# A graph network's second attention layer: its four heads beside its weight products, and the last layer's aggregation ahead of its product

## What was changed

The first product of the layer of four heads, the heads and the first units of the second product are interleaved on TensorE by a list of steps; each head starts when its two tiles are out. The heads now have target nodes on partitions for scores and exponents, divide by the sum of weights before a transpose, and make their outputs in one pass of unsplit values. ELU is spread over ACT, POOL, DVE, ACT and DVE. The low part of every weight block on POOL is made in three instructions in place of one, in the whole kernel. In the last layer the node values are scaled, split and aggregated ahead of the product, in place of the transposes, and the result is stored in three pieces.

```diff
-            def units_2():
-                keep_warm(W_U, 4)
-                pe.wait_ge(S("rz_ready"), H2 // 2)
-                seen = 0
-                for n, (kt, cb) in enumerate(unit_order(CT2, BY2)):
-                    if kt // 2 >= seen:
-                        pe.wait_ge(S("gt_ready"), kt // 2 + 1)
-                        seen = kt // 2 + 1
-                    unit(G2B, n, 3, CT2, BY2)
...
+                row, tr, warm_bank, fin = one_head_banks(a)
+                keep_warm(W_AL1, warm_bank)
+                pe.wait_ge(S("al_ready"), a // 2 + 2)
+                score_rows(0, row, 0).then_inc(S("rows_mm"), 1)
+                keep_warm(W_PT, warm_bank)
+                exp_transposes(n, 0, tr)
...
+            def heads_4(order):
+                seen = [0]
+                def product(j):
+                    m = j // 2
+                    def free(t):
+                        e = 2 * m + t
+                        if e >= 3:
+                            pe.wait_ge(S("unit_al"), e - 2)
+                    wide(G2A + j, j % 2, lambda t: g2a_bank(2 * m + t), hT[1], ("lnL", 6) if j < 2 else None,
+                         free=free if j % 2 == 0 else None)
+                def rows(m):
+                    pe.wait_ge(S("head_al"), m + 1)
+                    if m:
+                        pe.wait_ge(S("head_lr"), m)
+                    score_rows(m, 3, 0).then_inc(S("head_row"), 1)
+                def trans(m):
+                    pe.wait_ge(S("head_scaled"), m + 1)
+                    if m:
+                        pe.wait_ge(S("head_pT"), m)
+                    for st in range(NT):
+                        for dt in range(NT):
+                            i = pe.transpose(ps[:, 4, st * N + dt * P:st * N + (dt + 1) * P],
+                                             pN[:, m % 2, dt, st * P:(st + 1) * P], identity)
+                    i.then_inc(S("head_tr"), 1)
+                def outputs(m):
+                    pe.wait_ge(S("head_pT"), m + 1)
+                    for half in range(2):
+                        if m:
+                            pe.wait_ge(S("gt_ready"), 2 * (m - 1) + half + 1)
+                        for k in range(2):
+                            c0 = m * C2W + (2 * half + k) * P
+                            for st in range(NT):
+                                i = pe.matmul(ps[:, half, k * N:(k + 1) * N], hG[:, st, c0:c0 + P], pG[:, m % 2, st, :],
+                                              start=st == 0, stop=st == NT - 1)
+                        i.then_inc(S("out_mm"), 1)
+                def units(j):
+                    if j == 0:
+                        pe.wait_ge(S("unit_al"), 2 * H2)
+                    for n in range(UPB * j, UPB * (j + 1)):
+                        kt = unit_order(CT2, BY2)[n][0]
+                        if kt // 2 >= seen[0]:
+                            pe.wait_ge(S("gt_ready"), kt // 2 + 1)
+                            seen[0] = kt // 2 + 1
+                        unit(G2B, n, 3, CT2, BY2)
+                for step in order.split():
+                    {"A": product, "r": rows, "t": trans, "o": outputs, "u": units}[step[0]](int(step[1]))
...
-            for j in range(8):
-                if j >= 4 and j % 2 == 0:
-                    pe.wait_ge(S("gh_free"), j - 2)
-                wide(G2A + j, j % 2, g2a_bank(j // 2 * 2), hT[1], ("lnL", 6) if j < 2 else None)
-            pe.wait_ge(S("zsel_ready"), 1)
-            attention_T(2, H2, 2, 2, P, 4, (0, 0, 0, 0),
-                        "d2 f0 d3 f0 s0 f0 s1 o0 z0 s2 o1 s3 o2 z1 o3")
-            units_2()
+            heads_4("A0 A1 A2 r0 A3 A4 t0 r1 A5 o0 A6 t1 r2 A7 o1 u0 t2 r3 u1 o2 t3 u2 o3 u3 u4 u5 u6 u7")
             attention_1(3)
-            transposes(3)
+            keep_warm(W_LN, 3)
+            for half in range(2):
+                for t in range(NT):
+                    pe.wait_ge(S("node_lo"), 2 * t + half + 1)
+                for kt in range(3 * half, 3 * half + 3):
+                    n = 0
+                    for st in range(NT):
+                        for h in (hH, hL):
+                            m = pe.matmul(ps[:, kt // 2, kt % 2 * N:(kt % 2 + 1) * N], h[:, st, kt * P:(kt + 1) * P],
+                                          cntS[:, st, :], start=n == 0, stop=n == 3)
+                            n += 1
+                    if kt % 2:
+                        m.then_inc(S("lnT"), 1)
...
-            pe.wait_ge(S("gh_lo"), 3)
-            for dt in range(NT):
-                for fc in range(2):
-                    for st in range(NT):
-                        c = cntS[:, st, dt * P:(dt + 1) * P]
-                        for k, h in enumerate((hH, hL)):
-                            m = pe.matmul(ps[:, 4 + 2 * dt + fc, 0:384], c, h[:, st, fc * 384:fc * 384 + 384],
...
+            def heads_4(order):
+                def store(e):
+                    piece_wait(act, G2A, NAT_G2A, e, None)
+                    act.copy(hG[:, e % 2, e // 2 * 512:e // 2 * 512 + 512], ps[:, g2a_bank(e), :]).then_inc(S("gh_hi"), 1)
+                def small(m):
+                    act.wait_ge(S("head_row"), m + 1)
+                    if m >= 2:
+                        act.wait_ge(S("head_lr"), m - 1)
+                    act.activation(r2[:, m % 2, :], ps[:, 3, 0:N], ACT.Copy, scale=SLOPE).then_inc(S("head_r02"), 1)
+                def exps(m):
+                    act.wait_ge(S("head_lr"), m + 1)
+                    act.wait_ge(S("c2_ready"), 5 + m)
+                    for dt in range(NT):
+                        w = ps[:, 2, dt * N:(dt + 1) * N]
+                        i = act.activation(w, w, ACT.Exp, bias=c2[:, dt, m:m + 1])
+                    i.then_inc(S("head_ex"), 1)
+                def scale(m):
+                    act.wait_ge(S("head_p"), m + 1)
+                    for dt in range(NT):
+                        w = pN[:, m % 2, dt, :]
+                        i = act.activation(w, w, ACT.Copy, scale=zG[:, dt, m:m + 1])
+                    i.then_inc(S("head_scaled"), 1)
+                def evict(m):
+                    act.wait_ge(S("head_tr"), m + 1)
+                    if m >= 2:
+                        act.wait_ge(S("out_mm"), 2 * (m - 1))
+                    act.copy(pG[:, m % 2, :, :].rearrange("p s n -> p (s n)"), ps[:, 4, :]).then_inc(S("head_pT"), 1)
+                def elu_exp(p):
+                    act.wait_ge(S("out_mm"), p + 1)
                     if p >= 2:
...
+                        act.wait_ge(S("elu_g"), p - 1)
+                    for k in range(2):
+                        i = act.activation(ex[:, p % 2, k, :], ps[:, p % 2, k * N:(k + 1) * N], ACT.Exp,
+                                           bias=bcol[:, 32 + 2 * p + k:33 + 2 * p + k])
+                    i.then_inc(S("elu_ex"), 1)
+                def elu_hi(p):
+                    act.wait_ge(S("elu_g"), p + 1)
+                    act.copy(gTH[:, 2 * p:2 * p + 2, :].rearrange("p k n -> p (k n)"), ps[:, p % 2, :])\
+                       .then_inc(S("elu_hi"), 1)
...
-            tiles_natural(G2A, NAT_G2A, 8)
-            attention_T(H2, False, P, 32, (0, 0, 0, 0), G2B,
-                        "r0 r1 e0 r2 e1 c0 c1 r3 e2 c2 e3 c3 z0 b0 b1 b2 b3 z1 b4 b5 W3 b6 b7 W4 W5")
-            load_att2(ins["att22"], CT2 // 2)
+            heads_4("W0 H0 H1 W1 W2 R0 H2 X0 H3 W3 S0 W4 V0 R1 H4 X1 H5 W5 S1 e0 e1 h0 h1 W6 V1 R2 H6 X2 H7 W7 S2 e2 e3 "
+                    "h2 h3 W8 V2 R3 X3 W9 S3 e4 e5 V3 h4 h5 W10 e6 e7 h6 h7")
...
+            for t in range(NT):
+                for half in range(2):
+                    cs = slice(half * 384, half * 384 + 384)
+                    act.wait_ge(S("node_h"), 2 * t + half + 1)
+                    act.activation(hH[:, t, cs], hnat1[:, t, cs], ACT.Relu).then_inc(S("node_hi"), 1)
...
-                pool.tensor_tensor(wL[:, i % SPL, :], wraw[:, i % RAW, :], f(wH[:, i % SPL, :]), ALU.subtract)\
-                    .then_inc(S("w_lo"), 1)
+                for v in range(3):
+                    cs = slice(v * (BLK // 3), (v + 1) * (BLK // 3))
+                    m = pool.tensor_tensor(wL[:, i % SPL, cs], wraw[:, i % RAW, cs], f(wH[:, i % SPL, cs]), ALU.subtract)
+                m.then_inc(S("w_lo"), 1)
...
+            def elu_low(p):
+                pool.wait_ge(S("elu_ex"), p + 1)
+                w = ex[:, p % 2, :, :].rearrange("p k n -> p (k n)")
+                pool.tensor_scalar(w, w, 1.0, -1.0, ALU.min, ALU.add).then_inc(S("elu_t"), 1)
...
+            for step in "L0 L1 L2 L3 L4 L5 t0 t1 L6 L7 t2 t3 L8 L9 t4 t5 L10 t6 t7".split():
...
+            def heads_4(order):
+                def scores(e):
                     dve.wait_ge(S("gh_hi"), tiles[0] + 1)
                     tiles[0] += 1
...
+                    if e:
+                        dve.wait_ge(S("unit_al"), e)
+                    dve.wait_ge(S("mx_step"), mxs[0])
                     for v in range(2):
...
```

(249 more changed lines are left out.)

195 lines of the change are left out of this document (37 added, 158 removed).

## What the kernel has to compute

```python
x = x + _L0_gnn_ref(relu(layernorm(x)), ...)      # relational, gated
x = x + _L1_gnn_ref(relu(layernorm(x)), ...)      # attention, 8 heads of 96, then 1 head of 768
x = x + _L2_gnn_ref(relu(layernorm(x)), ...)      # attention, 4 heads of 512, then 1 head of 768
x = x + _L3_gnn_ref(relu(layernorm(x)), ...)      # graph convolution

# one attention layer (self loops added in L2)
h = (x @ W).reshape(N, H, C)
al_s = einsum('nhc,hc->nh', h, a_src); al_d = einsum('nhc,hc->nh', h, a_dst)
e = leaky_relu(al_s[src] + al_d[dst], 0.2)
ex = exp(e - segment_max(e, dst)[dst])
alpha = ex / (segment_sum(ex, dst)[dst] + 1e-16)
out = segment_sum(h[src] * alpha, dst) + bias     # then elu, and a second such layer with W2

# the graph convolution
h = x @ W
out = segment_sum(h[row] * (dinv[row] * dinv[col]), col) + b
```

## Baseline

| | before |
|---|---|
| measured, median | 767.68 us |
| profiled execution | 765.17 us, span 763.3 us |
| PE, weight loads busy | 706.3 us (93%), 591.2 us (77%) |
| DVE, ACT, POOL busy | 511.2, 442.9, 478.4 us |
| PE busy, 640 to 660, 660 to 680, 680 to 700, 700 to 710 us | 17.96, 18.64, 18.44, 8.28 us |
| DVE busy in the same stretches | 13.34, 15.86, 19.62, 2.76 us |
| granted TensorE clock, the same stretches | 1.00, 1.00, 1.00, 0.83 |

### One profiled run, no edit

One profiled execution on the slowest core, in us unless ns is written; L12 is line 12 of the kernel. 1 busy time (PEld: TensorE's weight loads), 2 busy tenths in 40 slices (PEclk: granted clock), 3 DMA queues, 4 the chain that ended last, 5 costly groups with the idle time before them and its releaser, 6 DMA issues.

```text
span 763.3 us, 12432 instructions
## 1 busy us (share of the span) xinstructions
PE 706.3 (93%) x4387; PEld 591.2 (77%) x4387; DVE 511.2 (67%) x862; ACT 442.9 (58%) x601; POOL 478.4 (63%) x268
## 2 busy tenths in 40 slices
PE   6999999989999999999889999897969999899996
PEld 3558889857777789899677777796859778698866
DVE  7982275399999943126499999735496644788363
ACT  3952453698888845445798888644343245363421
POOL 0003685689999967983899999957313258338820
PEclk9999999999999999999999999998989999999999
DMA  8031453261133024653333211346310435102301
GB/s 341 28 125 42 132 199 125 77 173 43 43 82 120 5 67 151 210 195 104 106 82 70 56 41 41 121 135 223 142 42 29 162 148 181 70 1 97 111 21 42
DMA packets 19455, 79.76 MB, mean 104 GB/s; under 512 B 3536, under 2 KB 3920, under 8 KB 19152
## 3 DMA queue, kind: packets, MB, share of 16 engines
q1 hardware_dynamic: 18832, 75.45, 30.6%
q10 hardware_dynamic: 576, 3.67, 1.2%
HBM read 65.74 MB, written 0.79 MB: 87 GB/s over the span
## 4 chain that ended last, share of the span: by engine, by line
PE 65%; DVE 18%; ACT 4%; POOL 4%; issue 4%; DMA 2%; SPq 2%; DVEq 0%; POOLq 0%; ACTq 0%
PE ps L308 12%; PE ps L309 12%; PE ps L310 12%; PE ps L593 8%; PE ps L610 6%; DVE prod L1532 5%; PE ps L488 3%; PE ps L411 3%; POOL fold L1276 2%; PE ps L574 2%; DMA lhs<-qgL 2%; DVE ru L1843 2%; ACT ps L1033 2%; PE ps L489 1%; POOL wL L1260 1%
## 5 line engine op out<-in xcount | busy, mean ns | idle before, releaser
L1260 POOL TENSOR_TENSOR wL<-wraw,wH 128x1536 fp32r<-128x1536 f32 x67 | 239.0, 3578 | 208.8 <-ACT wH L914 178.0
L1532 DVE TENSOR_TENSOR prod<-ps,qT 128x1024 f32<-128x1024 f32 x192 | 223.2, 1216 | 10.1 <-PE ps L610 7.4
L1276 POOL TENSOR_TENSOR fold<-prod 128x512 f32<-128x512 f32 x176 | 219.2, 1282 | 16.6 <-PE ps L610 15.1
L1033 ACT ACTIVATE ps<-ps 128x1024 f32<-128x1024 f32 x192 | 192.1, 1010 | 29.6 <-PE ps L593 25.7
L593 PE MATMUL ps<-sel,lhs 128*128 128x512 f32 x384 | 138.8, 445 | 17.0 <-DVE prod L1532 12.2
L914 ACT CAST wH<-wraw 128x1536 fp32r<-128x1536 f32 x70 | 103.4, 1478 | 84.2 <-PE ps L310 73.6
L610 PE MATMUL ps<-eye,fold 128*128 128x128 f32 x704 | 107.4, 276 | 2.5 <-POOL fold L1276 2.2
L610 PEld LDWEIGHTS ps<-eye,fold 128*128 128x128 f32 x704 | 87.8, 146 | 20.7 <-POOL fold L1276 2.1
L593 PEld LDWEIGHTS ps<-sel,lhs 128*128 128x128 f32 x384 | 58.3, 191 | 38.2 <-DVE prod L1532 29.5
L308 PE MATMUL ps<-wH,hTH 128*128 128x512 f32 (+1 forms) x216 | 80.8, 374 | 2.8 <-DVE hTL L1366 2.8
L309 PE MATMUL ps<-wL,hTH 128*128 128x512 f32 (+1 forms) x216 | 80.5, 373 | 0.0
(11 more groups left out here) (247 smaller groups left out, 1400.1 us busy)
## 6 DMA issues: line engine op xcount, KB each, us to landing
wraw<-in_weights SPq DMA_DIRECT2D x70, 768.0 KB, 4.4
lhs<-qgH SPq DMA_DIRECT2D x32, 96.0 KB, 2.8
lhs<-qgL SPq DMA_DIRECT2D x32, 96.0 KB, 2.4
lhs<-hgH SPq DMA_DIRECT2D x14, 192.0 KB, 2.7
lhs<-hgL SPq DMA_DIRECT2D x14, 192.0 KB, 3.1
arow<-in_att ACTq DMA_DIRECT2D x1, 2048.0 KB, 9.1
qT<-in_qT SPq DMA_DIRECT2D x1, 1536.0 KB, 8.4
arow<-in_att SPq DMA_DIRECT2D x2, 768.0 KB, 7.2
```

The lines of the kernel that those rows point to most:

```text
L1033: act.activation(z, z, ACT.Sigmoid).then_inc(S("sig_ready"), 1)
L1260: pool.tensor_tensor(wL[:, i % SPL, :], wraw[:, i % RAW, :], f(wH[:, i % SPL, :]), ALU.subtract)\
L1276: pool.tensor_tensor(fold[:, k % FR, :], src[:, 0:CH // 2], src[:, CH // 2:CH], ALU.add)\
L1532: dve.tensor_tensor(prod[:, k % PR, :].rearrange("p (l n) -> p l n", n=NB), banks(2 * (k % ZR), 2).rearrange("p (l n) -> p l n", n=NB), q. ...
```

## Measured

Run time went down by 0.93%.

The changed kernel took 761.8 us (median of 9 runs, 756.91 to 765.84) beside 768.25 us for the kernel before (9 runs, 767.49 to 774.81): a ratio of 0.9907, with a 95% interval of 0.9881 to 0.9932. It is 0.9% faster; 741 us had been predicted.

A forecast was written before the change was run, and what follows sets the result against it. TensorE's order was taken to set the end: in the four-head layer 78 us of its work plus 6.5 of queue waits, 84.5 against 109, saved 24.5, and the last layer 2.5. Predicted 741 us, between 734 and 750.

The forecast's parts named there:

- forecast of 84.5: Layer of four heads: 84.5 us in place of 109 before the change, so 24.5 us saved.
- The layer's sum: TensorE in the four-head layer: 33.7 us twice, outputs 7.6, score rows and transposes some 3; 78 us, plus 6.5 of waits.
- The kernel is faster: Whole kernel: faster by over 0.2% with chance 0.94, within 0.2% 0.02, slower 0.04.
- the tail behind the last layer's product: Last layer: evictions and 3.10 us of aggregation behind the product fall away, 4.9 us together.
- The allowance for queues: Four-head layer: 6.5 us added for places where one in-order queue on ACT or POOL holds the pipeline, above all last heads.
- The outputs: Heads' outputs on TensorE: 32 matmuls of 256 columns in one pass of unsplit values, about 7.6 us.
- The last layer: Last layer: 4.9 us fall away behind the product, 1.8 and 0.6 are added ahead of it; 2.5 us stay saved.
- the price of the work put ahead of the last product: Last layer, ahead of the product: 1.8 us of eviction and 0.6 us of aggregation beyond the transposes that go.

## Looking back

### Why the prediction was wrong, point by point

**Main cause.** The prediction put the heads' work beside the weight products and kept 6.5 us for queues. Interleaving hid the heads only in part, because they follow each other around a loop of in-order queues. One head's ELU waits on POOL behind a weight block's low part (3.74 us) and takes 3.81 us there for its two halves; ACT waits for it (21.4 us in the whole layer), and behind that wait stand ACT's next weight copy, the next head's eviction and the row copy of the head after. A turn took 18.7 and 17.3 us. With the middle step of ELU moved from POOL to DVE and nothing else, the layer took 93.2 us in place of 100.5, TensorE's waits in it 4.8 in place of 11.4, and the kernel 754.0 us (0.9771 of the kernel before [0.9722, 0.9820]) in place of 761.8 (0.9907 [0.9881, 0.9932]). That link is thus worth 7.3 of the 16.0 us by which the layer missed its forecast of 84.5.

**The layer's sum.** The forecast was 78 us of TensorE's own time and 6.5 us of waits; the profile has 89.1 and 11.4. Of the 11.1 us more of its own time, 7.2 are the heads' outputs, mis-sized as told below. Up to 3.4 more are the granted clock, for which the sum, priced at full speed, had nothing: it was 0.72 from 660 to 665 us and 0.66 from 685 to 690 us, each around a wait of 3.2 or 2.9 us (each 5 us stretch, times what its clock lacked of 1.00, gives the 3.4). With ELU on DVE the waits, 4.8 us, are within the allowance, and what stays is TensorE's own time, 88.4 us.

**What held.** The kernel is faster, the layer of four heads did shrink, from 109.0 to 100.5 us, and the tail behind the last layer's product went: from the product's last tile to the end it is 759.88 to 763.3 us, 3.4 us, where it was 754.53 to 763.3, 8.8 us; 4.9 us less had been forecast, and 5.4 came.

**The allowance for queues.** This is the first step that failed: the prediction gave 6.5 us to in-order queues holding the pipeline, and named an ELU step on POOL ahead of a split as one of the ways; the waits came to 11.4. The mechanism was right and the size wrong: POOL's step was not priced, and it is 1.9 us for 128 x 512 values, eight times in the layer. The 11.4 us of TensorE's waits are what is left after the products have hidden part of each turn. The allowance was one sum, put above all at the last heads; in the trace ACT waits for POOL with every head (4.6, 4.5 and 3.9 us for the first three), and the first two of these waits stand ahead of the third and the fourth head's row.

**The outputs.** They were sized at 7.6 us, from "8 matmuls of 384 columns in 2.84 us". Those were 8 records, and a product of unsplit values has two; the 32 outputs take 0.46 us each, 14.8 us together by that spacing. That term failed by 7.2 us. Repairing it alone does not shorten the layer, though: with outputs rounded so that one pass does, the layer still took 100.2 us. TensorE's waits grew from 11.4 to 16.7 us, and its own time fell by only 5.6 us while the outputs shrank by about 11, with a granted clock from 620 to 720 us of 0.90 in place of 0.97. With this and ELU on DVE together the layer took 91.8 us, still above the predicted 84.5: 11.3 us of waits and 80.5 of TensorE's own time, at a clock of 0.93. In that trace a 6.0 us wait ahead of the unit products, for the scores of the last tile in DVE's queue, is the largest piece; that it comes from the order of the queues is read from the trace and was not tried, so the last 7.3 us stay open in part. The Trainium skill (FP8 and Floating Point Precision, TensorE Precision Notes) has a full FP32 product as four passes. The traces agree: 0.46 us for an unsplit product of 256 columns, 0.12 us for a rounded one at the same granted clock of 1.00.

**The last layer.** The prediction had 2.5 us saved; the profile has 1.0 lost from the layer of four heads to the end. The step that failed is the price of the work put ahead of the last product: 2.4 us had been forecast (1.8 of eviction, 0.6 of aggregation), and from the last layer norm's statistics to the product it is 735.65 to 747.04 us, 11.4, where it was 5.0, so 6.4 more:

```profile
736.60 1.03 DVE stat L1351 x2
...
741.62 0.47 PE ps L308
```

TensorE, idle for 3.82 us while the node values were split, then ran the aggregation at a granted clock of 0.50, 5.46 us for 24 matmuls. With 14 more matmuls to keep it busy they took 3.10 us at a clock of 1.00, and the stretch from those statistics to the end 24.95 us, 1.75 less than the kernel before and 2.70 less than the changed one. The clock is thus about 2.4 of the 4.0 us by which this term missed; the rest is the splitting and the wait for it. The kernel's times (759.81 us, 0.9894 [0.9861, 0.9927]) do not show the gain clear of noise.

**Ahead of the layer.** Nothing had been forecast for the stages ahead, and in the profile the layer starts 7.6 us later. The changed kernel and its four variants that keep the three-piece low parts, all the same up to the layer, had starts at 619.4, 620.1, 615.3, 621.4 and 614.3 us in single profiles: 7 us apart without any difference in their code there. The later start goes with the granted clock. What the clock lacked of 1.00, times the length of each 20 us stretch up to the layer, adds up to 17.0 us in the changed kernel and 8.6 before: 8.4 more, for a start 7.6 later. One such stretch is 495 to 500 us, with a clock of 0.50 (1.2 GHz) in the changed kernel, and 1.00 before:

```profile
495.00:500.00 5.00, 4.54 (x21) 4.14 (x20) 0.22 (x1) 1.08 (x2) 3.38 (x3) 0.50 0.79 304
```

```profile
495.00:500.00 5.00, 5.00 (x43) 5.00 (x43) 1.98 (x2) 1.57 (x2) 1.15 (x1) 1.00 0.73 271
```

(Stretch, its length, busy us of PE, weight loads, DVE, ACT and POOL, granted clock, DMA share, GB/s.) Over the changed kernel's nine runs the clock of the span was between 0.969 (765.1 us) and 0.984 (756.91 us). Why the clock was lower stays open. The traces point to the three-piece low parts: by the same sum the clock lacked 8.6 us in both traces with one piece (starts at 611.8 and 614.0 us) and 13.6 to 17.2 in all six with three. The times don't settle it: with one piece put back in the changed kernel it took 758.87 us (0.9850 [0.9809, 0.9891]), while the three pieces alone in the kernel before made 769.02 us, 1.0011 [0.9980, 1.0042].

So the 27 us that the profile lacks against the forecast are 16.0 in the layer, 7.6 ahead of it and 3.5 behind it. By the medians, 6.5 us saved where 27 were forecast, about 21 are lacking.

### What to carry to other kernels

When stages are interleaved over in-order queues, follow one item's steps to the next item's first step through every queue: the turn of that loop, with whatever other work stands ahead in each queue, has to be shorter than the work meant to hide it. Work taken from an engine that isn't the loop's limit can come back as waits and as a lower clock: here the layer stayed at 100.2 us where it had been 100.5. Before a duration is multiplied, count how many records one instruction of the program leaves in the trace.

### What the runs showed of the hardware

A one-input step of POOL over 128 x 512 values (minimum, then addition) took 1.9 us, more than its two-input subtraction of the same size, 1.3 us; on DVE the same step took 0.59 to 1.37 us.

DVE steps of 128 x 2 values took 0.15 to 0.17 us at their shortest, but one took 1.28 us while POOL made a low part in pieces of about 1.28 us, and one 3.39 us when POOL made it in one instruction of 3.47. The Trainium skill (SBUF — State Buffer, Who interferes with whom) describes the port pair of these two engines as an exclusive lock, held for a whole instruction. The traces agree: the step of 3.39 us began 0.10 us after that POOL instruction and ended within 0.02 us of it.
